# Split and turn of the scan rows moved out of a stage of its own

### Which function is being tuned?

```python
x4 = x3 + y * sigmoid(conv2d(y4, w_sa, b_sa))        # end of layer 0
xn = layernorm_over_channels(x4)
xc, z = split(in_proj @ xn)                          # 192 channels each
u = silu(depthwise_conv3x3(xc) + conv_b)
# orders: rows, columns, rows backwards, columns backwards
x_dbl = einsum('kcd,bkdl->bkcl', x_proj_w, orders(u))  # 12 + 4 + 4 rows for each order
dts, Bv, Cv = split(x_dbl, [12, 16])
dt = softplus(dt_proj_w @ dts + dt_proj_b)
h[t] = exp(dt * A) * h[t-1] + dt * Bv * u            # four states for each channel
y = sum_over_states(h * Cv) + Ds * u                 # then the four orders are added
out = x4 + out_proj @ (layernorm(y) * silu(z))
```

### What does the change do?

The stage `split_and_turn` is gone. In the gate stage ScalarE writes the high bf16 part of B and C beside the float32 copy, GpSimd subtracts, ScalarE casts the middle part, GpSimd subtracts again for the low part, and the three parts are stored (bcs_rows) a chunk later than u. The scan stage reads row orders from there. For the column orders it loads strips into a buffer during the units 0 to 3 and 10 to 15, ScalarE turns them in eight copies (units 6 to 9 and 18 to 21), and they are stored before unit 32 needs them. VectorE and no longer GpSimd zeroes the hc buffers. The B and C rows come first in the projection, so that they start at lane 0.

```diff
+        bc_rest = sb("bc_rest", [NBC, NPX])
+        bc_parts = [sb(f"bc_parts{p}", [NBC, 3, NPX], BF16) for p in range(2)]
...
                 sp.wait_ge(xd_evac, k.c + 1)
-                sp.dma_start(d["dts"][:, b, :, px], xd[p][0:NDT, own]).then_inc(u_stored[p], DMA)
-                sp.dma_start(d["bc"][:, b, :, px], xd[p][NDT:NDT + NBC, own]).then_inc(u_stored[p], DMA)
+                sp.dma_start(d["dts"][:, b, :, px], xd[p][NBC:NBC + NDT, own]).then_inc(u_stored[p], DMA)
+
+            def store_parts(k):
+                lo, hi = 1 if k.is_first else 0, 1 if k.is_last else ROWS
+                px = bass.ds(k.s * NPX + (lo - 1) * WW, (hi - lo) * WW)
+                sp.wait_ge(low_ready, k.c + 1)
+                sp.dma_start(d["bcs_rows"].rearrange("k q n -> q k n")[:, :, px],
+                             bc_parts[k.p][:, :, lo * WW:hi * WW]).then_inc(parts_stored[k.p], DMA)
...
+            def split_rest(k):
+
+                pool.wait_ge(xd_evac, k.c + 1)
+                pool.wait_ge(mid_ready, k.c)
+                pool.wait_ge(low_ready, k.c)
+                nc.gpsimd.tensor_tensor(bc_rest[:], xd[k.p][0:NBC, :], bc_parts[k.p][:, 0],
+                                        ALU.subtract).then_inc(rest_ready, 1)
+
+            def split_low(k):
+
+                pool.wait_ge(mid_ready, k.c + 1)
+                pool.wait_ge(rest_ready, k.c + 1)
+                nc.gpsimd.tensor_tensor(bc_parts[k.p][:, 2], bc_rest[:], bc_parts[k.p][:, 1],
+                                        ALU.subtract).then_inc(low_ready, 1)
...
                     add_last_tap(k.back(4))
+                if k.back(6).is_convolved:
+                    split_low(k.back(6))
                 if k.is_real:
                     times_gate(k)
                 if k.back(1).is_real:
                     sum_squares(k.back(1))
+                if k.back(5).is_convolved:
+                    split_rest(k.back(5))
                 if k.is_real:
                     add_gated(k)
                 if k.back(5).is_convolved:
                     turn_u(k.back(5))
...
+                act.wait_ge(parts_stored[k.p], k.c_pairs * DMA)
+                if k.c >= 2:
+                    act.wait_ge(rest_ready, k.c - 1)
+                nc.scalar.copy(xd[k.p][:], xd_ps[0:NBC + NDT, :])
+                nc.scalar.copy(bc_parts[k.p][:, 0], xd_ps[0:NBC, :]).then_inc(xd_evac, 1)
+
+            def split_mid(k):
+
+                act.wait_ge(rest_ready, k.c + 1)
+                nc.scalar.copy(bc_parts[k.p][:, 1], bc_rest[:]).then_inc(mid_ready, 1)
...
                     take_xd(k.back(4))
-
-            image_loop(act, step, LATE, out=2)
+                if k.back(5).is_convolved:
+                    split_mid(k.back(5))
...
-def split_and_turn(nc, d):
...
-        @block.scalar
-        def _(act):
-            act.wait_ge(rows_loaded, SEGMENTS * DMA)
-            for n in range(STEPS):
-                nc.scalar.copy(cut(flat[0:BY_COL, :], n), cut(rows[0:BY_COL, :], n)).then_inc(by_row, 1)
-                act.wait_ge(rested, n + 1)
-                nc.scalar.copy(cut(parts[:, 1], n), cut(rest[:], n)).then_inc(middle, 1)
-
-        @block.vector
-        def _(dve):
-            dve.wait_ge(cols_loaded, 2 * SEGMENTS * DMA)
-            def turn(n):
-                columns = rows[BY_COL:2 * BY_COL, :].rearrange("p (h w) -> p w h", w=STRIP)
-                nc.vector.tensor_copy(cut(flat[BY_COL:2 * BY_COL, :], n).rearrange("p (w h) -> p w h", h=HH),
-                                      columns[:, n * STEP_COLS:(n + 1) * STEP_COLS, :]).then_inc(by_col, 1)
-
-            turn(0)
-            for n in range(STEPS):
-                dve.wait_ge(by_row, n + 1)
-                dve.wait_ge(by_col, n + 1)
-                nc.vector.tensor_copy(cut(parts[:, 0], n), cut(flat[:], n)).then_inc(high, 1)
-                dve.wait_ge(high, n + 1)
-                nc.vector.tensor_tensor(cut(rest[:], n), cut(flat[:], n), cut(parts[:, 0], n),
-                                        ALU.subtract).then_inc(rested, 1)
-                if n + 1 < STEPS:
-                    turn(n + 1)
-                dve.wait_ge(middle, n + 1)
-                dve.wait_ge(rested, n + 1)
-                nc.vector.tensor_tensor(cut(parts[:, 2], n), cut(rest[:], n), cut(parts[:, 1], n),
-                                        ALU.subtract).then_inc(low, 1)
-
-        @block.gpsimd
-        def _(pool):
-            pool.wait_ge(dts_loaded, 2 * SEGMENTS * DMA)
-            for n in range(STEPS):
-                cols = slice(n * STEP_COLS, (n + 1) * STEP_COLS)
-                nc.gpsimd.tensor_copy(turned_dts[:].rearrange("p (w h) -> p w h", h=HH)[:, cols, :],
-                                      dts[:].rearrange("p (h w) -> p w h", w=STRIP)[:, cols, :]).then_inc(turned, 1)
+SEGMENTS, SIDES = 4, 2
...
+        TURN_DTS, TURN_BCS, TURN_STEPS = 6, 18, 4
...
+                    if x.columns:
+                        s, at = divmod(k * UNIT, L // SIDES)
+                        rows = d["bcs_turned"][s, :, direction // 2, :, at:at + UNIT]
+                    else:
+                        rows = d["bcs_rows"][:, 2 * STATES * direction:2 * STATES * (direction + 1), k * UNIT:k * UNIT + UNIT]
+                    sp.dma_start(bcs[x.bcs_slot][ROW_RANK * i:ROW_RANK * (i + 1), :], rows).then_inc(bcs_loaded[x.bcs_slot], DMA)
+
+            def load_dts_to_turn(s):
+                strip = WW // SEGMENTS
+                for e in range(2):
+                    at = RANK * (2 * s + e)
+                    rows = d["dts"][2 * e + 1, 0].rearrange("r (h w) -> r h w", w=WW)[:, :, s * strip:(s + 1) * strip]
+                    sp.dma_start(turn_in[at:at + RANK, :].rearrange("p (h w) -> p h w", w=strip),
+                                 rows).then_inc(turn_loaded, DMA)
+
+            def load_bcs_to_turn(s, part):
+                strip = WW // SIDES
+                for e in range(2):
+                    at = 2 * STATES * (2 * (3 * s + part) + e)
+                    direction = 2 * e + 1
+                    rows = d["bcs_rows"][part, 2 * STATES * direction:2 * STATES * (direction + 1)]
+                    rows = rows.rearrange("r (h w) -> r h w", w=WW)[:, :, s * strip:(s + 1) * strip]
+                    sp.dma_start(turn_in[at:at + 2 * STATES, :].bitcast(BF16).rearrange("p (h w) -> p h w", w=strip),
+                                 rows).then_inc(turn_loaded, DMA)
+
+            def store_turned(n):
+                first = n - 1 - TURN_DTS
+                if 0 <= first < TURN_STEPS:
+                    to, m, bits = d["dts_turned"], first, FP32
+                elif 0 <= n - 1 - TURN_BCS < TURN_STEPS:
+                    to, m, bits = d["bcs_turned"].rearrange("s k e r x -> (s k e r) x"), n - 1 - TURN_BCS + TURN_STEPS, BF16
+                else:
+                    return
+                part = turn_out[m % 2][:].bitcast(bits) if bits == BF16 else turn_out[m % 2][:]
+                width, at = part.shape[1], m % TURN_STEPS
+                sp.wait_ge(turn_done, m + 1)
+                sp.dma_start(to[:, at * width:(at + 1) * width], part).then_inc(turn_stored[m % 2], DMA)
+
+            def turn_inputs(n):
+                if n < SEGMENTS:
+                    load_dts_to_turn(n)
+                store_turned(n)
+                if 0 <= n - TURN_DTS - TURN_STEPS < 3 * SIDES:
+                    load_bcs_to_turn(*divmod(n - TURN_DTS - TURN_STEPS, 3))
+                if n == TURN_BCS + TURN_STEPS:
+                    for i in range(2):
+                        sp.wait_ge(turn_stored[i], TURN_STEPS * DMA)
...
+                turn_inputs(x.n)
...
-            for i in range(2):
-                nc.gpsimd.memset(hc[i][:], 0.0)
...
+            for i in range(2):
+                last = nc.vector.memset(hc[i][:], 0.0)
+            last.then_inc(hc_zero, 1)
...
+            act.wait_ge(hc_zero, 1)
...
+            def turn(n):
+                if TURN_DTS <= n < TURN_DTS + TURN_STEPS:
+                    act.wait_ge(turn_loaded, 2 * SEGMENTS * DMA)
+                    strip, m, bits = WW // SEGMENTS, n - TURN_DTS, FP32
+                elif TURN_BCS <= n < TURN_BCS + TURN_STEPS:
+                    act.wait_ge(turn_loaded, (2 * SEGMENTS + 2 * 3 * SIDES) * DMA)
+                    strip, m, bits = WW // SIDES, n - TURN_BCS + TURN_STEPS, BF16
+                else:
+                    return
+                k = m % TURN_STEPS
+                cols = slice(k * strip // TURN_STEPS, (k + 1) * strip // TURN_STEPS)
+                act.wait_ge(turn_stored[m % 2], m // 2 * DMA)
+                by_row = turn_in[:].bitcast(bits) if bits == BF16 else turn_in[:]
+                by_col = turn_out[m % 2][:].bitcast(bits) if bits == BF16 else turn_out[m % 2][:]
+                nc.scalar.copy(by_col.rearrange("p (w h) -> p w h", h=HH),
+                               by_row.rearrange("p (h w) -> p w h", w=strip)[:, cols, :]).then_inc(turn_done, 1)
...
                 copy_c(x, 1)
```

(88 more changed lines are left out.)

### Where does the old version spend its time?

One profiled execution on the slowest core, in us unless ns is written; L12 is line 12 of the kernel. 1 busy time (PEld: TensorE's weight loads), 2 busy tenths in 40 slices (PEclk: granted clock), 3 DMA queues, 4 the chain that ended last, 5 costly groups with the idle time before them and its releaser, 6 DMA issues. The chain is left out here.

```text
span 3560.1 us, 33915 instructions; the slowest of 8 cores (3526.5 to 3560.1 us)
## 1 busy us (share of the span) xinstructions
PE 2740.4 (77%) x8292; PEld 1255.0 (35%) x8328; DVE 3065.3 (86%) x3633; ACT 2416.9 (68%) x3378; POOL 1962.5 (55%) x1367
## 2 busy tenths in 40 slices
PE   6999999738999996888762288777667767676768
PEld 2444444414545543332220022243212344444322
DVE  5999999968888882899993499999788999999968
ACT  4888878615555554788772387788667888888743
POOL 4666666514444444677661377689415655555654
PEclk9888888759888898898875699999879999999989
DMA  3122121023334432464323800000300000000038
GB/s 92 54 58 63 58 56 55 23 71 91 98 89 96 99 92 64 131 166 133 104 87 57 163 23 13 12 14 14 108 21 10 7 8 7 8 7 7 32 90 217
DMA packets 173514, 231.25 MB, mean 65 GB/s; under 512 B 37765, under 2 KB 84357, under 8 KB 171114
## 3 DMA queue, kind: packets, MB, share of 16 engines
q1 hardware_dynamic: 173322, 229.08, 25.3%
HBM read 125.24 MB, written 103.78 MB: 64 GB/s over the span
## 5 line engine op out<-in xcount | busy, mean ns | idle before, releaser
L2149 POOL TENSOR_TENSOR d_hc<-d_h,d_hc 128x512 f32<-128x512 f32 (+2 forms) x384 | 625.8, 1630 | 413.1 <-DVE d_h L2201 373.9
L2201 DVE TENSOR_TENSOR_SCAN d_h<-d_da,d_h,d_b_ps 128x512 f32<-128x512 f32 x680 | 840.7, 1267 | 12.8 <-issue 5.5
L2271 ACT ACTIVATE d_da<-d_dt,d_zero,d_a 128x512 f32<-128x512 f32 x704 | 515.8, 807 | 0.4
L2187 DVE TENSOR_TENSOR d_b_ps<-d_b_ps,d_du 128x1024 f32<-128x1024 f32 x352 | 425.8, 1210 | 63.6 <-PE d_b_ps L2349 52.9
L2389 PE MATMUL d_y_ps<-d_hc,d_ident 128*128 128x256 f32 (+1 forms) x1280 | 470.8, 492 | 10.3 <-POOL d_hc L2149 8.1
L348 DVE SCALAR_TENSOR_TENSOR a_acc_ps<-a_raw,a_wdw,a_acc_ps 96x512 f32<-96x512 f32 x693 | 461.5, 744 | 0.0
L641 PE MATMUL a_qkv_ps<-a_x,a_wqkv 96*96 96x512 f32 x768 | 422.0, 695 | 0.0
L2335 PE MATMUL d_raw_ps<-d_dts,d_w_dt 128*64 128x512 f32 (+1 forms) x480 | 205.0, 658 | 240.2 <-ACT d_dt L2262 134.2
L306 POOL TENSOR_TENSOR a_qc<-a_qc,a_prod 96x512 f32<-96x512 f32 x231 | 293.3, 1270 | 144.1 <-ACT a_prod L526 126.5
L2349 PE MATMUL d_b_ps<-d_bcs,d_sel 128*64 128x512 bf16 (+1 forms) x930 | 225.1, 400 | 141.2 <-DVE d_h L2201 138.3
L2130 POOL TENSOR_TENSOR d_du<-d_dt,d_u 128x512 f32<-128x512 f32 x176 | 248.4, 1411 | 141.0 <-ACT d_dt L2262 90.2
(11 more groups left out here) (228 smaller groups left out, 5341.8 us busy)
## 6 DMA issues: line engine op xcount, KB each, us to landing
b_raw<-v SPq DMA_DIRECT2D x64, 288.0 KB, 6.1
a_x_in<-in_x SPq DMA_DIRECT2D x32, 384.0 KB, 3.9
x<-a_x SPq DMA_DIRECT2D x32, 384.0 KB, 3.0
v<-a_v_raw SPq DMA_DIRECT2D x32, 384.0 KB, 4.4
b_x<-x SPq DMA_DIRECT2D x32, 384.0 KB, 5.2
x<-b_x SPq DMA_DIRECT2D x32, 384.0 KB, 3.2
y<-b_y SPq DMA_DIRECT2D x32, 384.0 KB, 2.8
c_y<-y SPq DMA_DIRECT2D x32, 384.0 KB
```

The costliest lines, as they stand in the source:

```text
L2149: nc.gpsimd.tensor_tensor(c, states, c, ALU.mult).then_inc(hc_ready, 1)
L2187: nc.vector.tensor_tensor(b_ps[:, n], b_ps[:, n], du[x.p][:].unsqueeze(1).broadcast_to([LANES, 2, UNIT]), ALU.mult).then_inc(dbu_ready, 1)
L2201: nc.vector.tensor_tensor_scan(x.run(h[x.p][:, n]), x.run(da[x.p][:, n]), x.run(b_ps[:, n]), initial, ALU.mult, ALU.add).then_inc(scanned, 1)
L2271: nc.scalar.activation(da[x.p][:, n], dt[x.n % DT_DEPTH][:], ACT.Exp, scale=a[:, o:o + 1], bias=zero[:, 0:1]).then_inc(da_ready, 1)
```

### How fast was the old version?

| what | value |
|---|---|
| times, median of 3 (lowest to highest) | 3542.41 us (3533.37 to 3561.0) |
| profiled execution, time / span of its slowest core | 3561.94 us / 3560.1 us |
| busy: VectorE, TensorE, ScalarE, GpSimd | 86%, 77%, 68%, 55% |
| first load of the stage between the gate stage and the scans is issued at | 1909.7 us |
| its VectorE work, first and last start | 1934.1 us, 1971.6 us |
| zeroing of the two hc buffers by GpSimd, each | 1.80 us |
| gate stage, 1600 to 1800 us: ScalarE idle before L1631 (waiting for the projection) | 41.9 us in 14 chunks |

### What was expected?

It took the three pieces to follow each other, with the between-stage wholly on the path and ScalarE without slack in the gate stage: 3542 - 85 - 3.5 + 35 + 5 + 5 = 3498 us, range 3465 to 3525.

### What happened to the run time?

Run time went up by 2.2%.

| | before | after |
|---|---|---|
| median of four runs each | 3551.7 us | 3617.69 us |
| ratio to before, 95% interval | | 1.0218 (1.0184 to 1.0252) |
| profiled execution, time / span of its slowest core | 3561.94 / 3560.1 us | 3616.75 / 3614.9 us |

The kernel became 2.2% slower, about 77 us. The ratio leaves out one run of each four, in which one die (four of the eight cores) ran at a lower clock, so it is not the quotient of the two medians, and in the profiled execution of before cores 4 to 7 ran at 0.865 against 0.895 of the others.

What follows compares the result with a forecast made beforehand.

Steps and rivals of the forecast that it cites:

- The stage between gate and scans: Between gate stage and scans: its transfers run alone, nothing overlaps, all on the path; removing it saves about 85 us.
- the zeroing: Start of the scans: moving the zeroing of the two hc buffers off GpSimd saves another 3.5 us.
- the last chunk's tail: End of the gate stage: the last chunk's split and store hang there and cost 5 us.
- ScalarE's two extra copies: Gate stage: two more 512-wide copies a chunk, 0.58 us each, charged 1.0 to 1.16 us for 33 chunks: 35 us.
- GpSimd's two subtractions: Gate stage: 1.26 us each, bringing GpSimd to about 12.8 us a chunk, still below the chunk's length.
- ScalarE's only wait: Gate stage, second half: ScalarE has 10.4 us of work, otherwise waits only for the projection its own SiLU releases.
- nearly tied: Gate stage, first half: ScalarE and VectorE were taken as almost equally loaded, at 13.9 us a chunk.
- The scans cost 5 us: Scans: four copies of 1 us, four of 2 us and small transfers behind the u loads cost about 5 us.
- The strongest way to the other side: Gate stage: ScalarE and GpSimd wait mutually, 3 us a chunk; scans stall 20 us; 3578 us; slower by over 1%: 0.04.

### Why was the prediction wrong?

Forecast were 3498 us and a faster kernel; measured was one 2.2% slower (ratio 1.0218, profiled execution 3616.75 us). The main cause is waiting between the in-order queues of ScalarE, GpSimd and the sync engine in the gate stage, which grew by 136.9 us; two small changes of order and buffers, with all of the added work kept, took 126 us of it away.

- *The stage between gate and scans gives back 85 us, the zeroing 3.5 us, the last chunk's tail costs 5 us (together -83.5).* Right in kind and in sum: the stretch from the last convolution to the first decay fell from 123.9 to 40.3 us, by 83.6. That this agrees to 0.1 us is luck. In the medians over the cores the stage, from its first load to the scans' first zeroing, had taken 88.8 us; the start of the scans, from that zeroing to the first decay, fell by 2.9 us (23.1 to 20.2); and the tail behind the last convolution grew by 8.1 us (12.1 to 20.2). These errors cancel.
- *In the gate stage ScalarE's two extra copies cost 1.0 to 1.16 us a chunk, 35 us in all, and GpSimd's two subtractions nothing, as it stays below a chunk's length.* This is the step that failed. The gate stage grew by 136.9 us. The added instructions were as short as reckoned (0.57, 0.61, 1.14 and 1.15 us), and they were not the cause. The prediction counted work on each engine and took ScalarE's only wait to be the one for TensorE. It did not follow the new waits: that ScalarE may write a buffer only when its store has landed, where the sync engine issues this store last in its step, and that GpSimd's low part, first in its step, waits for what ScalarE does last in its own. Both waits stand in the diff above, and so does the low part's place; that the store comes last in the sync engine's step does not show in the lines printed there.
- *What the main cause is.* A loop over the in-order queues of ScalarE, GpSimd and the sync engine. With four buffers for the bf16 parts in place of two, and all work in place, the gate stage fell from 589.5 to 509.5 us. With the low part moved behind the sum of squares alone it fell to 548.1 us, and with both to 463.3 us. So 126 of the 137 us were waits that order and buffers make. With the two subtractions and the middle cast left out, but the store still last in its step and two buffers, the stage took 511.4 us and ScalarE still waited 76.4 us for the store, so this wait comes without that work. With both mended the kernel took 3493.42 us, 1.2% faster than before (ratio 0.9877, 0.9861 to 0.9894).
- *The work itself.* What is left of the gate stage's growth with both mended is 10.7 us, not 35. In a window of that kernel's first half (1500 to 1600 us) VectorE was busy 98.6 us of 100 (140 instructions, 19 a chunk: 13.6 us a chunk, against 13.9 before). In the second half a chunk took 15.2 us (125 instructions in 1700 to 1800 us), against 14.5. So the windows say that the first half hid the added work behind VectorE and the second paid for it; no run isolated it. TensorE's granted clock differed too, 1.00 against 0.93 in the first window and 0.79 against 0.83 in the second, and what that gave or cost is open, as is whether ScalarE's or GpSimd's share of the work costs the second half: there GpSimd, busy 81.3 us of 100 against 68.6 before, also waited 10.5 us for ScalarE's squares, against 2.1. The prediction called ScalarE and VectorE "nearly tied" in the first half and charged it in full. Its own rows say otherwise: ScalarE was busy 84.3 us of 100 there and VectorE 96.2, which leaves ScalarE 2.2 us of a chunk's 13.9, more than the 1.16 added.
- *The scans cost 5 us.* They cost 24.4. Without the eight turning copies they took 1413.3 us in place of 1430.4, so 17.1 us are the copies: these took 1.97 us (four) and 3.77 us (four), not 1 and 2 us. The forecast sizes fit copies that read their rows in order (1.04 us for 1024 elements); these read 128 bytes apart. The other 7.3 us, which the spread over the cores makes uncertain, may come from a wait of TensorE of 8.7 us at the start of the scans, for rows of B and C whose load was issued late, behind the strip loads; no run took it away.
- *The strongest way to the other side* named the right mechanism, ScalarE and GpSimd waiting for each other, at 3 us a chunk and 3578 us; it was 4.1 us a chunk (136.9 / 33), and a slower kernel was held to be unlikely (0.04). With the store moved to the head of the sync engine's step, and two buffers kept, the gate stage took 512.2 us, so the larger half (77 us) came from the queue's order, which that way did not name.

### What carries over to other kernels?

When work moves into a stage whose engines are nearly full, do not only add it to each engine's busy time. Follow every new semaphore once around: who sets it, what stands in front of the setter in its own in-order queue, and what stands behind the waiter. A value that one engine makes at the end of its step should not be wanted at the head of another's, and a store that frees a buffer should be issued when its data are final, not after stores that wait for later work; if it has to be late, more buffers hide it. Four buffers and one call moved, a few lines in all, turned 2.2% slower into 1.2% faster.

### What did the runs show of the hardware?

- ScalarE's copy of 1024 float32 elements took 1.04 us in order and 1.97 us when it read them 128 bytes apart; with 2048 bf16 elements, also 128 bytes apart, it took 3.77 us. So the elements counted and not the bytes. VectorE took 1.06 us for a turn of 1024 float32 elements with the same stride in the kernel before, GpSimd 1.88 us. The Trainium skill ("SBUF — State Buffer", section "Specifications (TRN2)") says that accesses which leave a 16-byte line each time pay a penalty. ScalarE's doubled time agrees. For VectorE no run shows it either way: the traces have no float32 copy of it in order with 1024 elements, and the nearest, a cast of 1024 elements to bf16 in order, took 0.69 us.
- Transfers in pieces of 128 bytes fill the DMA engines with little data. Two windows of the kernel after, at the start of the scans, mostly the u loads in the first and the strip loads in the second:
```profile
2065.00:2075.00 10.00, 8.38 (x31) 2.59 (x29) 8.67 (x9) 7.47 (x10) 6.21 (x4) 1.00 1.03 225
...
2085.00:2095.00 10.00, 3.48 (x11) 1.46 (x12) 2.41 (x3) 0.68 (x1) 3.56 (x2) 0.52 1.04 62
```
Both keep the DMA engines full (1.03 and 1.04), at 225 GB/s and at 62. The Trainium skill ("DMA: Bandwidth & Descriptors", section "Why small descriptors are slow (HBM only)") names a fixed overhead for each packet; the trace agrees in direction. In the second window VectorE was busy 2.41 us of 10, and the granted clock, the mean over the window, fell to 0.52.
- Issuing one such load took the sync engine's queue 26.34 us while the u loads were under way, and 3.00 us for two of them later (2087.54). Why it was held is left open.
